# Attention scores as eight 32-row products in four shared PSUM banks

### What is the reference?

```python
def step(S, inp):
    qc, kc, vc, gc = inp
    b = jnp.cumsum(gc, axis=-2)
    qe = qc * jnp.exp(b)
    A = jnp.einsum('bhik,bhjk->bhij', qe, kc * jnp.exp(-b)) * mask
    o = jnp.einsum('bhck,bhkv->bhcv', qe, S) + jnp.einsum('bhij,bhjv->bhiv', A, vc)
    bl = b[:, :, -1:, :]
    S = jnp.exp(bl[:, :, 0, :])[..., None] * S + jnp.einsum('bhck,bhcv->bhkv', kc * jnp.exp(bl - b), vc)
    return (S, o)
```

### Which lines change?

The masked copies of q (`qbd`) and the mask `hmask` go. Each head's scores are now one product over the 32 rows that hold that head in the transposed q and k, eight products in all. Four heads side by side in the rows write four different PSUM banks, which are one tile `ps_four`: two score banks and those of `ps_v` and `ps_bs`, whose first 256 columns are borrowed. The scores so wait for the copy of v out of its bank, and the output projection for both masked copies. The masked copies each take two banks.

```diff
@@
-        qbd = flat[0][:, 0:2 * D].rearrange("p (g n t) -> p g n t", g=2, n=HG)
         am = flat[0][:, 2 * D:4 * D].rearrange("p (n t) -> p n t", n=H)
+        am_by_bank = flat[0][:, 2 * D:4 * D].rearrange("p (g n t) -> p n g t", g=2, n=HG)
+        causal4 = causal[:].bitcast(I32).unsqueeze(1).unsqueeze(1).broadcast_to([P, 2, 2, P])
...
-        ps_v = ph.ps("ps_v", [P, D])
         ps_zg = ph.ps("ps_zg", [P, 2 * D])
-        ps_bs = ph.ps("ps_bs", [P, D])
-        ps_a = [ph.ps(f"ps_a{g}", [P, HG, P]) for g in range(2)]
-        ps_low, ps_dec = ps_zg[0:LOW, 0:P], ps_a[1][:, 0, 0:4]
+        ps_four = ph.ps("ps_four", [P, HG, D])
+        ps_v, ps_bs = ps_four[:, 2], ps_four[:, 3]
+        ps_a = ps_four[:, :, 0:2 * P].rearrange("p n (g t) -> p n g t", g=2)
+        ps_low, ps_dec = ps_zg[0:LOW, 0:P], ps_four[:, 1, D - 4:D]
...
@@ VectorE
-                    if inside(i):
-                        wait(dve, S["qkT"], i + 1)
-                        wait(dve, S["a1"], i)
-                        for g in range(2):
-                            dve.tensor_tensor(qbd[:, g], bc(ps_T[:, g, :], 1, HG), hmask[:], ALU.mult).then_inc(S[f"qbd{g}"], 1)
...
                         for g in range(2):
-                            wait(dve, S[f"a{g}"], i + 1)
+                            wait(dve, S["a"], i + 1)
                             dve.sem_inc(S["a_ok"], 1)
-                            dve.copy_predicated(am[:, g * HG:(g + 1) * HG], bc(causal[:].bitcast(I32), 1, HG),
-                                                ps_a[g][:]).then_inc(S[f"am{g}"], 1)
+                            dve.copy_predicated(am_by_bank[:, 2 * g:2 * g + 2], causal4, ps_a[:, 2 * g:2 * g + 2]).then_inc(S["am"], 1)
...
@@ TensorE
                         wait(pe, S["og"], j + 1)
                         wait(pe, S["qkT"], min(j + 2, NT) if isinstance(j, int) else j + 2)
-                        wait(pe, S["qbd1"], min(j + 2, NT) if isinstance(j, int) else j + 2)
...
                     if inside(i):
                         wait(pe, S["qkT"], i + 1)
+                        wait(pe, S["am"], 2 * i)
+                        wait(pe, S["v_sb"], min(i + 2, NT) if isinstance(i, int) else i + 2)
+                        wait(pe, S["decay"], i + 1)
+                        wait(pe, S["es"], i + 1)
                         for g in range(2):
-                            wait(pe, S[f"qbd{g}"], i + 1)
-                            wait(pe, S["decay"], i + 1)
-                            pe.matmul(ps_a[g][:], qkT[:, 2 + g], qbd[:, g], start=True, stop=True).then_inc(S[f"a{g}"], 1)
+                            for hh in range(HG):
+                                rows = slice(hh * HK, (hh + 1) * HK)
+                                op = pe.matmul(ps_a[:, hh, g], qkT[rows, 2 + g], qkT[rows, g], start=True, stop=True)
+                        op.then_inc(S["a"], 1)
...
                         wait(pe, S["ogT_lo"], j + 1)
+                        wait(pe, S["am"], 2 * min(j + 2, NT) if isinstance(j, int) else j * 2 + 4)
                         wait(pe, S["es"], min(j + 2, NT) if isinstance(j, int) else j + 2)
...
                         wait(pe, S["sbd"], i + 1)
+                        wait(pe, S["am"], i * 2 + 2)
...
                         for g in range(2):
-                            wait(pe, S[f"am{g}"], i + 1)
                             for hh in range(HG):
```

More of the change, by code:

```diff
@@ L1042, in attention @@
     HG = 4
-    CONSTS = 11 + 3 + 3 + 2 * HG + 1
+    CONSTS = 10 + 3 + 3 + HG + 1
     with Phase(nc, "at", recycle=True) as ph:
@@ L1047, in attention @@
                  "s x1 bn bn_ok mv ve rstd y t1 t2 r2 h hT_t hT_hi hT_lo low low_sb gate_p z ab ez lz ls sig gs bs dec "
-                 "eb enb es decay qe ke kd qk_t qkT qbd0 qbd1 v v_sb u_p sbd s2 s_tmp a0 a1 a_ok am0 am1 qk o osq ss ms8 r8 on og "
+                 "eb enb es decay qe ke kd qk_t qkT v v_sb u_p sbd s2 s_tmp a a_ok am qk o osq ss ms8 r8 on og "
                  "og_t ogT_hi ogT_lo wo x2 sq msd rh2 h2 h2_t h2_hi h2_lo base idx_in idx_ok").split()
@@ L1065, in attention @@
         cum16, suf16, causal = sb("cum16", [P, P]), sb("suf16", [P, P]), sb("causal", [P, P])
-        chunk16, hmask, keep = sb("chunk16", [P, 2]), sb("hmask", [P, HG, P]), sb("keep", [P, NT // 4])
+        chunk16, keep = sb("chunk16", [P, 2]), sb("keep", [P, NT // 4])
         vmask = sb("vmask", [P, HG, HV])
@@ L1175, in ms @@
                     made.chain(pool.memset(ap, v))
-                for ap, v in ((cum16, 1 / 16), (suf16, 1 / 16), (causal, 1.0), (chunk16, 1 / 16), (hmask, 0.0), (vmask, 0.0),
+                for ap, v in ((cum16, 1 / 16), (suf16, 1 / 16), (causal, 1.0), (chunk16, 1 / 16), (vmask, 0.0),
                               (keep, 1.0), (power, -0.5), (low[0], 1.0), (low[1], 1.0), (state, 0.0)):
@@ L1186, in _ @@
                     ms(vmask[n * HK:(n + 1) * HK, n, :], 1.0)
-                for n in range(HG):
-                    ms(hmask[n * HK:(n + 1) * HK, n, :], 1.0)
                 ms(keep[:].rearrange("p (a b) -> p a b", b=TILES_B // 4)[:, :, 0:1], 0.0)
@@ L1242, in step @@
                         wait(act, S["ss"], i - 1)
-                        act.activation(osq[:], ps_v[:], ACT.Square).then_inc(S["osq"], 1)
+                        act.activation(osq[:], ps_v, ACT.Square).then_inc(S["osq"], 1)
                     n, m = i + 1, i + 2
@@ L1283, in step @@
                         wait(act, S["o"], n - 1)
-                        act.copy(v_sb[nu][:], ps_v[:]).then_inc(S["v_sb"], 1)
+                        act.copy(v_sb[nu][:], ps_v).then_inc(S["v_sb"], 1)
                     if inside(i - 1):
@@ L1346, in step @@
                         wait(dve, S["og"], j)
-                        dve.tensor_tensor(on[:].rearrange("p (h v) -> p h v", h=H), ps_v[:].rearrange("p (h v) -> p h v", h=H),
+                        dve.tensor_tensor(on[:].rearrange("p (h v) -> p h v", h=H), ps_v.rearrange("p (h v) -> p h v", h=H),
                                           bc(r8[:], 2, HV), ALU.mult).then_inc(S["on"], 1)
@@ L1426, in step @@
                         wait(dve, S["base"], j - 1)
-                        dve.tensor_tensor(x2[nu][:], ps_bs[:], y[(r + 3) % 4][:], ALU.add).then_inc(S["x2"], 1)
+                        dve.tensor_tensor(x2[nu][:], ps_bs, y[(r + 3) % 4][:], ALU.add).then_inc(S["x2"], 1)
                     if inside(m):
@@ L1474, in step @@
                         pe.matmul(ps_bs[:, KEY:], suf16[:], ls[u][:, 0:KEY], start=True, stop=True).then_inc(S["bs"], 1)
-                        wait(pe, S["am1"], i)
+                        wait(pe, S["am"], 2 * i)
                         for g in range(2):
@@ L1505, in step @@
                         weights(V)
-                        project(ps_v[:], nu, wh[V]).then_inc(S["v"], 1)
+                        project(ps_v, nu, wh[V]).then_inc(S["v"], 1)
                     if inside(i):
@@ L1534, in step @@
                         wait(pe, S["ogT_lo"], j + 1)
+                        wait(pe, S["am"], 2 * min(j + 2, NT) if isinstance(j, int) else j * 2 + 4)
                         wait(pe, S["es"], min(j + 2, NT) if isinstance(j, int) else j + 2)
                         for kc in range(KC):
-                            op = split_matmul(pe, ps_bs[:], [ogT[hf][:, kc, :] for hf in range(2)],
+                            op = split_matmul(pe, ps_bs, [ogT[hf][:, kc, :] for hf in range(2)],
                                              [wh[O][hf][:, kc, :] for hf in range(2)], kc == 0, kc == KC - 1)
```

### Where does the old version spend its time?

The page is one execution under the profiler, slowest core; times in us unless marked ns, Lnnn a source line. Parts: engine busy times, 40 slices in busy tenths (PEclk is TensorE's granted clock), DMA queues, the critical chain, the costliest instruction groups (busy, mean ns, idle before and its releaser), DMA issues. The chain is left out here.

```text
span 2498.2 us, 34262 instructions
## 1 busy us (share of the span) xinstructions
PE 2039.0 (82%) x10377; PEld 1598.3 (64%) x10378; DVE 1068.0 (43%) x2195; ACT 667.0 (27%) x1297; POOL 525.9 (21%) x645
## 2 busy tenths in 40 slices
PE   6422599949999999999499999999999863799900
PEld 4211488837777777777388888888888631578800
DVE  5548422246777777777353121121122164122234
ACT  1223333333333433333252111111111121233300
POOL 0765011122333333332100000000000026100055
PEclk9766799969999999999799999999999976899955
DMA  5466477741222222221334011011010089466577
GB/s 190 102 230 218 162 247 246 234 144 47 77 80 78 79 79 78 76 76 51 99 100 148 1 68 68 1 67 67 0 67 17 18 319 367 155 197 199 166 225 220
DMA packets 175473, 316.19 MB, mean 127 GB/s; under 512 B 24649, under 2 KB 69850, under 8 KB 174186
## 3 DMA queue, kind: packets, MB, share of 16 engines
q1 hardware_dynamic: 143282, 225.06, 26.8%
q0 software_dynamic: 32128, 90.33, 11.6%
HBM read 172.47 MB, written 142.87 MB: 126 GB/s over the span
## 5 line engine op out<-in xcount | busy, mean ns | idle before, releaser
L796 PE MATMUL e_ps_y<-M,e_xT 128*128 x1728 | 436.5, 402 | 4.9 <-issue 3.2
L796 PEld LDWEIGHTS e_ps_y<-M,e_xT 128*128 128x128 f32 x1728 | 318.5, 190 | 70.7 <-issue 8.8
L796 PE MATMUL ff_ps_g<-ff_hh,ff_w 128*128 128x512 f32 x1056 | 263.0, 398 | 19.6 <-DMA ff_hh<-h2T 19.6
L887 DVE TENSOR_TENSOR e_xT<-e_ps_T,e_xT 128x512 fp32r<-128x512 f32 x144 | 99.6, 692 | 399.9 <-ACT e_xT L894 399.9
L1709 DVE TENSOR_TENSOR ff_act<-ff_ps_u,ff_sg 128x512 f32<-128x512 f32 x88 | 60.8, 691 | 472.0 <-PE ff_ps_u L796 449.9
L796 PE MATMUL ff_ps_u<-ff_hh,ff_w 128*128 128x512 f32 x1056 | 261.0, 396 | 0.0
L796 PE MATMUL ff_acc<-ff_wd,ff_aT 128*128 128x512 f32 x1056 | 260.7, 396 | 0.0
L796 PEld LDWEIGHTS ff_ps_g<-ff_hh,ff_w 128*128 128x128 f32 x1056 | 199.8, 189 | 68.5 <-DMA ff_hh<-h2T 20.0
L796 PEld LDWEIGHTS ff_ps_u<-ff_hh,ff_w 128*128 128x128 f32 x1056 | 198.5, 188 | 48.4
L796 PEld LDWEIGHTS ff_acc<-ff_wd,ff_aT 128*128 128x128 f32 x1056 | 198.5, 188 | 48.0
L459 POOL MEMSET r_eps<- 128x1 f32 x2 | 0.2, 101 | 830.6 <-POOLq L1602 770.7
(11 more groups left out here) (267 smaller groups left out, 2967.9 us busy)
## 6 DMA issues: line engine op xcount, KB each, us to landing
e_xt<-dispatched SPq DMA_DIRECT2D x144, 256.0 KB, 2.7
routed<-e_yt SPq DMA_DIRECT2D x144, 256.0 KB, 2.3
m_store<-M POOLq DMA_DIRECT2D x64, 256.0 KB, 2.8
h2T<-at_h2T SPq DMA_DIRECT2D x32, 512.0 KB, 3.3
ff_hh<-h2T SPq DMA_DIRECT2D x8, 2048.0 KB, 10.5
M<-m_store SPq DMA_DIRECT2D x4, 4096.0 KB, 24.4
table<-sp_zero SPq DMA_DIRECT2D x4, 2048.0 KB, 19.3
r_xn<-in_L_attn_x_dram SPq DMA_DIRECT2D x8, 1024.0 KB, 7.1
```

Of the source, the lines that this page charges most:

```text
L796: m = pe.matmul(out, lhs[a], rhs[b], start=first and n == 0, stop=last and n == 2)
L887: dve.tensor_tensor(xT[u][1][:], ps_T[u][:], xT[u][0][:].bitcast(F32), ALU.subtract).then_inc(low, 1)
```

### How long did it take before?

| what | value |
|---|---|
| median of 3 runs | 2493.47 us (2491.97 to 2497.08) |
| profiled execution: time, span | 2499.73 us, 2498.2 us |
| 850 to 900 us of the span: TensorE, VectorE, ScalarE, GpSimd busy | 49.78, 38.06, 20.69, 15.60 us of 50 |
| granted TensorE clock in that stretch | 1.00 |
| z product (L1497) of two tiles in turn: start | 995.62 us, 1016.10 us |

### What was expected?

TensorE was taken to bound the attention loop; the shorter scores only pay for the wait for v, and the masked copies' wait costs about 0.3 us a tile, about 9 us over 32 tiles: 2503 us, range 2491 to 2516.

### Did it help?

About level: a run takes 0.3% more time than it did.

| | before | after |
|---|---|---|
| median of 14 runs | 2497.06 us (2491.97 to 2500.33) | 2502.88 us (2499.43 to 2507.85) |
| ratio, 95% interval | | 1.003 (1.0021 to 1.0038) |
| profiled execution: time, span | 2499.73, 2498.2 us | 2506.49, 2505.0 us |
| 850 to 900 us: TensorE, VectorE busy of 50 us | 49.78, 38.06 us | 47.53, 34.43 us |
| one tile of the loop, z product to z product | 20.48 us (every fourth 20.92) | 20.89 us (every fourth 21.31) |

The medians of before differ between the first three runs (2493.47 us) and all fourteen; the ratio goes by all of them.

What follows compares the result with a forecast made beforehand.

Steps and rivals of the forecast that it cites:

- TensorE is the limit of the loop: Attention loop: TensorE, busy 49.8 of 50 us, sets the pace; one tile takes 20.48 us.
- Taken alone, the shorter scores would give back about 1 us a tile: Score products without new waits: eight short products for two would save about 1 us a tile, some 30 us.
- The scores shrink to 0.45 to 0.9 us: Score products on TensorE: from about 1.7 us to 0.45 to 0.9 us, judged by the state update's small products.
- The wait for the copy of v eats the saving: Scores wait for ScalarE's copy of v, begin near 1001.5 and end near 1002.1, where they ended before.
- The wait for the masked copies adds 0.3 us a tile: Output projection waits for both masked copies, ending at 1005.28; it begins near 1005.3, not 1004.98: about 0.3 us lost.
- Thirty-two tiles make about 9 us: Whole loop: about 0.3 us lost in each of 32 tiles, a little more where VectorE resets the state.
- The time itself: Whole kernel: 2503 us, range 2491 to 2516; chance of slower by over 0.2% 0.67.
- The way to the other side: VectorE's chain and copy of v over 0.8 us earlier, scores 0.45 us: tile gains 0.4 us, near 2480 us; faster 0.13.

### Why was the prediction right?

**The main cause, as measured.** The kernel became slower, 2497.06 to 2502.88 us (ratio 1.003, 1.0021 to 1.0038), because the two borrowed PSUM banks put two waits on TensorE's path that cost 0.89 us a tile, and the rest of the change gives back only 0.44 us. The first is the wait of the scores for ScalarE's copy of v, the second that of the output projection for VectorE's masked copies. Each was taken away by an edit: the first by borrowing a half of the bank of z in place of that of v, the second by moving VectorE's variance operations, so that the copies end earlier.

| kernel | one tile | time |
|---|---|---|
| old scores, variance operations moved | 20.44 us | 2491.86 us |
| new scores, neither wait | 20.00 us | 2474.63 us |
| new scores, wait for v alone | 20.57 us | 2491.26 us |
| new scores, wait for the masked copies alone | 20.87 us | 2505.53 us |
| new scores, both waits (the kernel after) | 20.89 us | 2502.88 us |

The wait for v alone costs 0.57 us and that for the masked copies alone 0.87 us; both together cost little more than the second, which ends last. The tiles compare more directly than the times, since moving the variance operations also shortens the filling of the pipeline, by 4.3 us with the old scores.

**TensorE is the limit of the loop.** Right in the main, with a wait left out. A tile took 20.48 us and takes 20.89 us; TensorE's busy time in 50 us fell from 49.78 to 47.53 us at a granted clock of 1.00, so the loss is waiting and not slower work. But 49.78 of 50 us do not show that nothing else held TensorE before. In every steady tile of the kernel before, the Q/K projection begins about 0.06 us after VectorE's state update ends (1002.06 and 1002.12 us), near the time at which the scores are through as well; which of the two it waited for there, the lines do not settle. In every fourth tile, where VectorE also resets the state and it ends 0.43 us later, the tile is 0.44 us longer: there it is the state. The busy time hides this wait, as the records of the scores run on to 1002.32 us (1000.44 + 1.88), past the start of the projection.

**Taken alone, the shorter scores would give back about 1 us a tile.** Not borne out, though the forecast time did not rest on it. The scores do hold TensorE 1.68 - 0.65 = 1.03 us less. With both borrowed banks' waits away, a tile is only 0.44 us shorter than with the old scores, since the Q/K projection then waits for the state update. That ends 5.99 instead of 6.44 us after the start of the tile's z product, 0.45 us earlier, because VectorE no longer makes the masked copies of q. No run has the shorter scores without this earlier state update, so what they give by themselves is not measured.

**The scores shrink to 0.45 to 0.9 us.** Right: 0.65 us from their start to the next product. The row that served for it, the state update by 32-column products, was the nearest in kind. The Trainium skill, in "TensorEngine Tiling (Array Packing)", section "Theoretical Speedup", gives up to four times for a dimension of at most 32. The trace shows 1.68 / 0.65 = 2.6 times for the time that the scores hold TensorE, so the measurement stays well under that bound.

**The wait for the copy of v eats the saving.** Right: the scores start about 1.05 us later than they could (1.64 us after the start of the transposes ahead of them, and 0.59 us with that wait away), against the 1.03 us that they are shorter. The Q/K projection behind them begins 6.63 us after z instead of 6.50; the forecast had it where it was. Removing the old masked copies of q let VectorE's ls (the log-sigmoid of the gates, behind ScalarE's lz) begin 0.46 us earlier (3.67 instead of 4.13 us after z; 0.43 was forecast), which shortened the wait, since ls, the sigmoid and the copy of v follow each other.

**The wait for the masked copies adds 0.3 us a tile.** Right in the cause: with the copies earlier, a tile fell from 20.89 to 20.57 us. The copies were forecast to end at 1005.28, 9.66 us after z, and end 9.65 us after it; the projection was forecast to begin near 1005.3, and begins 9.70 us after z. The period grew by 0.41 and not 0.3 us. A term of the sum was missing: in these runs a projection that waited for its bank also lost the load of its first weights ahead of time. Before, the first load came 0.22 us ahead of the first product; now both start together at 1012.77, and from there to the next transposes it takes 2.86 us instead of 2.75.

**Thirty-two tiles make about 9 us.** The sum was a little short for the loop, and the total came out lower in parts that it left out. Between the first and the last z product the loop grew from 632.95 to 644.47 us, by 11.5 us. Of that, the start of the next stage shows 9.35 us (1247.77 to 1257.12): the loop began 0.3 us earlier, the pipeline drains 0.7 us faster, and the wait for the next stage's first transfer was 1.1 us shorter. The rest of the way to the 6.8 us between the two spans lies in stages that the change doesn't touch. The stretch between the last SwiGLU product and the last expert product (387.1 us before, 384.8 us after) is between 385.6 and 386.9 us in the profiles of the four other kernels, in all of which it has the same code, so these last 2.5 us can't be put down to the change.

**The time itself.** 2503 us was forecast and 2502.88 us measured, but on a base that further runs put at 2497.06 us and not 2493.47 us: the forecast loss was 9.5 us, the measured one 5.8 us by the medians and 7.5 us by the ratio. The agreement of the last digits is luck; the sign and the mechanism are not.

**The way to the other side.** It had VectorE's chain to the masked copies moving forward by over 0.8 us. It moved by 0.44 us, as ls waits for lz on ScalarE, which ends 3.64 us after z in both kernels. In the run where the masked copies did come a further 1.2 us earlier and the bank of v was not borrowed, a tile took 20.00 us, 0.48 us less than before, and the kernel 2474.63 us; the way to the other side named 0.4 us and 2480 us. That the time is lower still is in part the move of the variance operations, which with the old scores also took 5.5 us off.

### What carries over to other kernels?

When a faster operation borrows a buffer, list who must leave that buffer before it and who must wait for it after it, and compare each release with the time at which the waiting engine would arrive; a product that is 1 us shorter is worth nothing if its bank comes free 1 us later. List also what the next operation waits for: here the state update let no more than 0.45 us of that 1 us through. A busy share of nearly all can hide such a wait; it stood in the row of the weight load (0.62 us). Of two waits on the same engine the longer idle time need not be the one that counts: taking away 0.98 us of idle time gave 0.02 us a tile here, taking away the later, shorter one gave 0.32 us, and both together gave 0.89 us. An engine that idles ahead of its own chain (VectorE's 2.12 us ahead of ls) is the place to put work that now stands between a release and the engine that waits for it.

### What did the runs show of the hardware?

A wait on TensorE cost more than its idle time in the records of the products. With the wait for the masked copies these records leave 0.04 us (1009.70 + 3.03 to 1012.77 us), but the late projection began 0.21 us after its place behind the Q/K projection (3.07 instead of 2.86 us), and then took 0.11 us more, with the first weights loaded together with the first product instead of 0.22 us ahead. With the copies moved earlier both were gone, and a tile was 0.32 us shorter.

Going over to products of 32 rows may cost a little: with no wait ahead of them, they began 0.59 us after the start of the transposes of the gated output, where the old scores began 0.46 us after it. The Trainium skill, in "TensorEngine Tiling (Array Packing)", section "Key Properties", says that "Changing tiling mode (not just tile) drains the TensorE"; a delay of at most 0.13 us agrees with that, though no run here separates it from the changed waits.
